# Quantised x through 8-bit integers and a reordered last product in a fused vision-transformer kernel

## The chip, the cores and the metric

The kernel runs on one core of a Trainium2 chip. The metric is the device time in microseconds (us) of one execution. Inside the core five engines work side by side, each with its own instruction stream: TensorE (PE in the profile; its weight loads are PEld), VectorE (DVE), ScalarE (ACT), GpSimd (POOL), and SyncE (SP), which here issues DMA transfers. They synchronise by semaphores: an instruction can wait until a semaphore has reached a value, and increments another when it is done.

## What is computed

The input is x, 16 sequences of 256 tokens with 256 features. Three blocks follow one another.

```python
h = token_mixer(x)                      # exp weights over tokens, sigmoid gate, LayerNorm
h = h + differential_attention(layernorm(h))
h = h + ffn(layernorm(h))

def ffn(x):                             # x: [16, 256, 256], I = 704
    xq   = fake_quant(x, clip_x)        # clip(round(x / s), -128, 127) * s, s from max|x| of the whole tensor
    gate = xq @ quant(w_gate).T         # [.., 704]
    up   = xq @ quant(w_up).T
    h    = fake_quant(silu(gate) * up, clip_down)   # again one scale for the whole tensor
    return h @ quant(w_down).T          # [.., 256]
```

The two scales of `fake_quant` are maxima over the whole tensor. So the feed-forward block (ffn) can't begin before all of its input exists, and its last product can't begin before all of `silu(gate) * up` exists. Integers up to 128 are exact in bf16, so the products run on bf16 operands that hold the integers, and the scales are multiplied in afterwards.

## The kernel before, in words

**Stages.** Mixer and attention run over the 16 sequences, interleaved by hand-written orders (`FIRST_FILLS`, `FILLS`, `LAST_FILLS`), and end at about 570 us of the trace. They leave `x2t`, the normalised input of the ffn in f32, features on partitions, [128, 2, 4096], and `hall`, the residual. The change doesn't touch them. The ffn block is a second part of the program with its own streams (lines 2178 to 2507). It works in NC = 8 chunks of CH = 512 tokens.

**First products.** For each chunk c there are NI = 6 tiles of 128 hidden features (the last has 64). TensorE makes gate and up of a tile (two matmuls each, line 2430) into one of three PSUM buffers, so a tile reuses what the tile three before it used. Per chunk the other engines do this, each in the order written out in its stream:

- ScalarE: for each tile the silu of gate (line 2249); for odd tiles also `ups`, the scaled copy of up (line 2255); after tile 3 comes `round_x(c + 2)` (line 2238), which works for the chunk after next. A silu of tile t waits until the product of tile t - 3 is made, because `sil` has three buffers. The silu of tile 3 so waits for VectorE's product of tile 0.
- VectorE: the product silu * up of the even tiles 0, 2 and 4 (line 2328). After tile 0 comes `quantise(c + 1)` (lines 2306 and 2309), after tile 2 the maximum over half a chunk of `hid` for the chunk before, and after tile 4 that of this chunk (`largest`, line 2319).
- GpSimd: the product of the odd tiles 1, 3 and 5 (line 2226), and a clearing of 64 rows of `hid` (line 2230).

**Rounding of x.** A float is rounded to an integer by adding MAGIC = 1.5 * 2^23. ScalarE writes x * inv + MAGIC back into `x2t` in f32 (`round_x`, with two operands of one value per partition, the scale `inv` and the bias `magic`). VectorE then takes the maximum with MAGIC - 128 and subtracts MAGIC, writing bf16 (line 2306), waits for itself, and takes the minimum with 127 in place (line 2309). Chunk 0 has its first step done by VectorE in the stage before.

**Last products.** When the maximum over all of `hid` is known, it is turned into a scale through TensorE. `hid` is then quantised in the same manner, two chunks first in smaller pieces (lines 2347 and 2350), the others whole (lines 2384 and 2387). For chunk c TensorE does `down(c)` (line 2468: 12 matmuls of 512 columns), ScalarE scales the result into `dts` (line 2278), TensorE transposes it with 8 transposes in `turn_down(c)` (line 2480), VectorE adds the residual (`finish`, line 2403), and SyncE sends 512 KB out (line 2499). `turn_down(c - 1)` stands behind `down(c)` in TensorE's stream. The last chunk, 7, is done in two halves of 256 tokens: 2 x 12 matmuls of 256 columns, two scalings (line 2269), 2 x 4 transposes, two residual additions (line 2398), and two transfers of 256 KB (line 2503).

```python
                    down(NC - 1, 2)
                    turn_down(NC - 2)
                    turn_down(NC - 1, 2)
```

Of the kernel before, what the change touches and what calls it, by code (L numbers as in the profile page):

```python
# [5 lines left out]
ALU = mybir.AluOpType  # L6
ACT = mybir.ActivationFunctionType
AX = mybir.AxisListType
F32 = mybir.dt.float32
BF16 = mybir.dt.bfloat16  # L10
U8 = mybir.dt.uint8
# [2 lines left out]
P = 128  # L14
# [4 lines left out]
NK = E // P  # L19
# [9 lines left out]
NI = (I + P - 1) // P  # L29
PARTS = [(0, 2), (2, NI)]  # L30
ROWS = [min(P, I - P * t) for t in range(NI)]
CH = 512
NC = NB * L // CH
# [172 lines left out]
def build(nc, xt, xn, wa, ba, ob, wbt, maskt, outw, lng, lnb, wq, wk, wv, wo, nw, bo, dwt,  # L206
# [3 lines left out]
    with ExitStack() as keep:  # L210
        def sem(name):
            return keep.enter_context(nc.semaphore(name))

        def kept(name, shape, dt=F32):
            return keep.enter_context(nc.sbuf_tensor(name, shape, dt))
# [4 lines left out]
        x2t = kept("x2t", [P, NK, NB * L])  # L220
# [3 lines left out]
        wdt = kept("wdt", [P, NI, E], BF16)  # L224
# [8 lines left out]
        inv = kept("inv", [P, 2])  # L233
        magic = kept("magic", [P, 1])
# [16 lines left out]
        F = {n: sem("ffn_" + n) for n in """constants inverse_ready top_ready top_turned top_found top_spread scale_ready  # L251
            x_magic x_floor xq_ready gate_done up_done silu_done ups_ready even_ready odd_ready hid_max chain
            tile_magic tile_floor tile_ready rest_magic first_clamp hq_ready down_done scaled down_turned out_ready""".split()}
# [10 lines left out]
        with ExitStack() as work:  # L264
            def sb(name, shape, dt=F32):
                return work.enter_context(nc.sbuf_tensor(name, shape, dt))
# [1908 lines left out]
        with ExitStack() as ffn:  # L2175
# [2 lines left out]

            hid = sb("hid", [P, NI, NB * L])
            xq = sb("xq", [P, NK, NB * L], BF16)  # L2180
            sil = sb("sil", [P, 3, CH])
            ups = sb("ups", [P, NI // 2, CH])
            hmx = sb("hmx", [P, 2, NC])
# [3 lines left out]
            hq = x2flat[:, 0:NI * CH].bitcast(BF16).rearrange("p (s t l) -> p s t l", s=2, t=NI)  # L2187
# [6 lines left out]
            dnt = [banks[:, 2 * par:2 * par + 2, :] for par in range(2)]  # L2194
# [18 lines left out]
            def cols(c):  # L2213
                return slice(c * CH, (c + 1) * CH)

            with nc.Block() as block:
# [16 lines left out]
                @block.scalar  # L2233
                def _(act):
                    act.wait_ge(F["inverse_ready"], 1)
                    def round_x(c):
                        v = x2t[:, :, cols(c)]
                        nc.scalar.activation(v, v, ACT.Identity, bias=magic[:], scale=inv[:, 0:1]  # L2238
                                             ).then_inc(F["x_magic"], 1)

                    round_x(1)
                    act.wait_ge(F["scale_ready"], 1)
                    for c in range(NC):
                        for t in range(NI):
                            r = ROWS[t]
                            act.wait_ge(F["gate_done"], ntile(c, t) + 1)
                            if c > 0 or t >= 3:
                                made(act, c, t - 3)
                            nc.scalar.activation(sil[0:r, t % 3, :], gup[0:r, t % 3, 0, :], ACT.Silu,  # L2249
                                                 scale=sga[0:r, 0, t:t + 1]).then_inc(F["silu_done"], 1)  # L2250
                            if t % 2:
                                act.wait_ge(F["up_done"], ntile(c, t) + 1)
                                if c > 0:
                                    made(act, c - 1, t)
                                nc.scalar.activation(ups[0:r, t // 2, :], gup[0:r, t % 3, 1, :], ACT.Copy,  # L2255
                                                     scale=sga[0:r, 1, t:t + 1]).then_inc(F["ups_ready"], 1)
                            if c < NC - 2 and t == 3:
                                round_x(c + 2)

                    def hid_magic(v, s):  # L2260
                        nc.scalar.activation(v, v, ACT.Identity, bias=magic[:], scale=inv[:, 1:2]).then_inc(s, 1)

                    def scale_last(h):
                        c = NC - 1
                        v = slice(h * L, (h + 1) * L)
                        act.wait_ge(F["down_done"], NC + h)
                        act.wait_ge(F["down_turned"], c - 1)
                        for k in range(NK):
                            last = nc.scalar.activation(dts[:, c % 2, k, v], dnt[(c + h) % 2][:, k, 0:L], ACT.Copy,
                                                        scale=sda[:, k:k + 1])  # L2270
                        last.then_inc(F["scaled"], 1)

                    def scale_down(c):
                        act.wait_ge(F["down_done"], c + 1)
                        if c >= 2:
                            act.wait_ge(F["down_turned"], c - 1)
                        for k in range(NK):
                            last = nc.scalar.activation(dts[:, c % 2, k, :], dnt[c % 2][:, k, :], ACT.Copy,
                                                        scale=sda[:, k:k + 1])
                        last.then_inc(F["scaled"], 1)  # L2280

                    act.wait_ge(F["inverse_ready"], 2)
                    for t in range(2, NI):
                        hid_magic(hid[:, t, cols(0)], F["tile_magic"])
                    hid_magic(hid[:, 2:NI, cols(1)], F["tile_magic"])
                    hid_magic(hid[:, :, cols(2)], F["rest_magic"])
                    act.wait_ge(F["scale_ready"], 2)
                    for c in range(NC - 1):
                        scale_down(c)
                        if c + 3 < NC:  # L2290
                            hid_magic(hid[:, :, cols(c + 3)], F["rest_magic"])
                    for h in range(2):
                        scale_last(h)

                @block.vector
                def _(ve):
# [6 lines left out]

                    def quantise(c):
                        ve.wait_ge(F["x_magic"], c + 1)
                        nc.vector.tensor_scalar(xq[:, :, cols(c)], x2t[:, :, cols(c)], MAGIC - QMAX - 1.0, MAGIC,  # L2306
                                                ALU.max, ALU.subtract).then_inc(F["x_floor"], 1)
                        ve.wait_ge(F["x_floor"], c + 1)
                        nc.vector.tensor_scalar(xq[:, :, cols(c)], xq[:, :, cols(c)], QMAX, None, ALU.min
                                                ).then_inc(F["xq_ready"], 1)  # L2310
# [12 lines left out]
                    for c in range(NC):  # L2323
                        for t in range(0, NI, 2):
                            r = ROWS[t]
# [88 lines left out]
                def _(pe):  # L2414
                    for _ in range(4):
                        nc.tensor.matmul(gup[:, 0, 0, :], wgt[:, 0, 0:P], wgt[:, 0, 0:L * 2], start=True, stop=True)
                    for c in range(NC):
                        pe.wait_ge(F["xq_ready"], c + 1)
                        for t in range(NI):
                            r = ROWS[t]  # L2420
# [36 lines left out]
                                                        hq[0:r, c, t, :], start=t == 0, stop=t == NI - 1)  # L2457
                        last.then_inc(F["down_done"], 1)

                    def down(c, halves=1):  # L2460
                        pe.wait_ge(F["hq_ready"], c - 1)
                        n = CH // halves
                        for h in range(halves):
                            pe.wait_ge(F["scaled"], c - 1 + h)
                            for k in range(NK):
                                for t in range(NI):
                                    r = ROWS[t]
                                    last = nc.tensor.matmul(dnt[(c + h) % 2][:, k, 0:n],  # L2468
                                                            wdt[0:r, t, k * P:(k + 1) * P], hq[0:r, c % 2, t, h * n:(h + 1) * n],
                                                            start=t == 0, stop=t == NI - 1)  # L2470
                            last.then_inc(F["down_done"], 1)

                    def turn_down(c, halves=1):
                        if c >= 2:
                            pe.wait_ge(F["out_ready"], c - 1)
                        for h in range(halves):
                            pe.wait_ge(F["scaled"], c + h + 1)
                            for q in range(h * TT // halves, (h + 1) * TT // halves):
                                for k in range(NK):
                                    last = nc.tensor.transpose(  # L2480
                                        dnp[c % 2][:, q // 2, (q % 2) * E + k * P:(q % 2) * E + (k + 1) * P],
                                        dts[:, c % 2, k, q * P:(q + 1) * P], ident[:])
                            last.then_inc(F["down_turned"], 1)
# [4 lines left out]
                    for c in range(2, NC - 1):  # L2488
                        down(c)
                        turn_down(c - 1)  # L2490
                    down(NC - 1, 2)
                    turn_down(NC - 2)
                    turn_down(NC - 1, 2)

                @block.sync
# [49 lines left out]
```

## Time and profile before

| what | us |
|---|---|
| median of 3 runs (lowest, highest) | 676.51 (676.33, 678.57) |
| the profiled execution, its own time | 680.21 |
| its span, first to last instruction | 678.4 |
| busy in the span: PE, DVE | 609.6, 539.1 |
| busy in the span: ACT, POOL | 390.0, 442.4 |
| ffn block, first to last instruction | about 106 (572.7 to 678.4) |

Times in rows are measured from the start of the span. In the timeline an instruction's end may lie up to 0.1 us behind the next one's start on the same engine, because neighbours overlap; the distance from start to start is what one costs in a full stream.

### The profile page before, as it was taken

What the parts mean: (1) busy time and instruction counts of PE and PEld (TensorE: products, weight loads), DVE (VectorE), ACT (ScalarE), POOL (GpSimd) and SP (SyncE); (2) the same over time, 40 slices, a digit from 0 to 9 for tenths busy, and PEclk for the clock granted to TensorE, in tenths of its full rate; (3) what the DMA queues carried; (4) which work ended last, traced back from release to release, by engine and by line L of the source; (5) the groups of instructions that cost most, each with busy time, mean ns of one, the idle gap of its engine ahead of it and who ended that gap; (6) DMA issues with size and microseconds to landing.
All of it is one profiled execution on the core that took longest, in us unless ns stands there. A gap on an engine that the chain in (4) does not pass through costs nothing. (4 is left out here: it accounts for less than half of the span.)

```text
span 678.4 us, 14381 instructions
## 1 busy us (share of the span) xinstructions
PE 609.6 (90%) x4549; PEld 371.7 (55%) x4549; DVE 539.1 (79%) x1003; ACT 390.0 (57%) x738; POOL 442.4 (65%) x540
## 2 busy tenths in 40 slices
PE   5276889999999999999999999999998996888896
PEld 3153656565767666666657676666654543222243
DVE  2867487887888797979888887979877745899885
ACT  1541346554655556555556555565546554998693
POOL 6225377786878878787968788787876682666100
PEclk9759699999999999999999999999999999999999
DMA  7407253635536272635355362726154300000024
GB/s 229 133 22 196 75 114 112 140 115 83 165 78 164 57 185 70 147 115 102 129 95 164 79 167 51 186 70 147 66 123 133 58 1 0 2 0 1 0 95 155
DMA packets 95479, 68.23 MB, mean 101 GB/s; under 512 B 5073, under 2 KB 95185, under 8 KB 95441
## 3 DMA queue, kind: packets, MB, share of 16 engines
q1 hardware_dynamic: 95440, 67.75, 38.5%
q8 instruction: 20, 0.33, 0.2%
q14 instruction: 19, 0.15, 0.1%
HBM read 38.11 MB, written 29.36 MB: 99 GB/s over the span
## 5 line engine op out<-in xcount | busy, mean ns | idle before, releaser
L1560 DVE TENSOR_REDUCE nm<-rg 128x2 f32<-128x512 f32 x256 | 165.1, 684 | 22.5 <-PE rg L502 20.6
L1198 ACT ACTIVATE pr<-ex 128x512 f32<-128x512 f32 x256 | 138.5, 593 | 71.9 <-PE ex L502 69.2
L1974 POOL TENSOR_TENSOR pair<-pr 128x1024 f32<-128x1024 f32 x64 | 151.1, 2360 | 7.6 <-ACT pr L1198 7.4
L502 PE MATMUL rg<-kst,qst 96*128 96x256 bf16 x512 | 92.7, 279 | 10.2 <-DVE nm L1560 6.7
L502 PE MATMUL ex<-qst,kst 98*128 98x256 bf16 x512 | 78.7, 273 | 1.1 <-ACT pr L1198 0.6
L502 PE MATMUL osum<-pr,vs 128*32 128x256 f32 x1024 | 75.3, 388 | 1.6 <-DVE tt L1588 1.6
L502 PEld LDWEIGHTS rg<-kst,qst 96*128 96x128 bf16 x512 | 37.8, 98 | 64.8 <-DVE nm L1560 42.4
L502 PE MATMUL gen<-ewt,ekv 128*128 128x256 f32 x256 | 63.2, 392 | 0.1
L502 PEld LDWEIGHTS ex<-qst,kst 98*128 98x128 bf16 x512 | 44.9, 97 | 25.0 <-issue 11.1
L1600 DVE RECIPROCAL yw<-yw 128x256 f32<-128x256 f32 x32 | 56.1, 1753 | 1.1
L1999 POOL TENSOR_TENSOR spl<-rest,spl 128x512 bf16<-128x512 f32 x32 | 37.1, 1159 | 29.2 <-ACT spl L1261 28.7
L502 PEld LDWEIGHTS gen<-ewt,ekv 128*128 128x128 f32 x256 | 47.1, 193 | 12.2 <-issue 5.0
L1944 POOL TENSOR_SCALAR var<-mv 128x2 f32<-128x2 f32 x48 | 9.3, 194 | 66.2 <-DVE mv L1552 64.7
L2226 POOL TENSOR_TENSOR hid<-ups,sil 128x512 f32<-128x512 f32 (+1 forms) x24 | 30.7, 1281 | 22.5 <-ACT ups L2255 22.3
L502 PEld LDWEIGHTS osum<-pr,vs 128*32 128x32 f32 x1024 | 23.9, 108 | 27.9 <-issue 20.2
L1225 ACT ACTIVATE mrow<-rg 16x256 bf16<-16x256 bf16 x32 | 11.9, 371 | 47.3 <-PE rg L549 47.3
L1611 DVE TENSOR_TENSOR rest<-gen,spl 128x512 f32<-128x512 f32 x32 | 22.0, 686 | 20.8 <-ACT spl L1256 20.8
L502 PE MATMUL osum<-pair,ones 128*32 128x256 f32 x512 | 38.1, 386 | 0.0
L505 PE MATMUL gen<-ident,x 128*128 128x128 f32 x128 | 20.9, 287 | 18.1 <-issue 14.0
L1933 POOL TENSOR_TENSOR rst<-var,expo 128x2 f32<-128x2 f32 x48 | 34.5, 719 | 4.0
L502 PE MATMUL gen<-ows,yt 128*128 128x256 f32 x128 | 32.1, 395 | 4.2 <-DVE yt L1603 4.1
L2430 PE MATMUL banks<-xq,wut 128*128 128x512 bf16 (+1 forms) x96 | 28.8, 382 | 7.3 <-DVE hid L2328 7.1
(165 smaller groups left out, 1250.3 us busy)
## 6 DMA issues: line engine op xcount, KB each, us to landing
split_scratch<-spl SPq DMA_DIRECT2D x32, 384.0 KB, 2.9
qst<-split_scratch SPq DMA_DIRECT2D x32, 384.0 KB, 5.8
kst<-split_scratch SPq DMA_DIRECT2D x32, 384.0 KB, 7.2
split_scratch<-spl SPq DMA_DIRECT2D x32, 256.0 KB, 2.7
xts<-in_xt SPq DMA_DIRECT2D x16, 256.0 KB, 2.8
xns<-in_xn SPq DMA_DIRECT2D x16, 256.0 KB, 3.1
split_scratch<-spl SPq DMA_DIRECT2D x32, 128.0 KB, 2.0
out_h<-x2t SPq DMA_DIRECT2D x7, 512.0 KB, 2.9
```

The source lines that it names most:

```text
L502: return nc.tensor.matmul(o, a, b, start=start, stop=stop)
L505: return nc.tensor.transpose(o, a, ident[:])
L1198: nc.scalar.activation(pr[:, u % 4, 2 * half:2 * half + 2, :], ex[:, half, :], ACT.Exp, scale=float(FH) ** -0.5).then_inc(S["exp_done"], 1)
L1225: nc.scalar.activation(mrow[:, g, :], rgh[0:2 * SLOTS, n % 2, 0:L], ACT.Copy).then_inc(S["row_copied"], 1)
L1560: nc.vector.tensor_reduce(nm[:, b[1] % 2, j // 4 % 2, c:c + 2], rg[:, n % 2, :].rearrange("p (s k) -> p s k", s=2), AX.X, ALU.max, negate= ...
L1600: link(nc.vector.reciprocal(yw[:, c, :], yw[:, c, :]))
L1611: nc.vector.tensor_tensor(rest[:, side, :], gen[:, bank, :], spl[:, side, 0, :], ALU.subtract).then_inc(S["qk_rest"], 1)
L1933: nc.gpsimd.tensor_tensor(dst, src, expo[:], ALU.pow).then_inc(s, 1)
L1974: nc.gpsimd.tensor_tensor(ps2[:, m % 2], pr[:, 2 * m % 4], pr[:, 2 * m % 4 + 1], ALU.add).then_inc(S["pair_ready"], 1)
L1999: nc.gpsimd.tensor_tensor(spl[:, side, 2, :], rest[:, side, :], spl[:, side, 1, :], ALU.subtract).then_inc(S["qk_split"], 1)
L2226: nc.gpsimd.tensor_tensor(hid[0:r, t, cols(c)], ups[0:r, t // 2, :], sil[0:r, t % 3, :], ALU.mult).then_inc(F["odd_ready"], 1)
L2430: last_mm = nc.tensor.matmul(gup[0:r, t % 3, n, :], w[:, k, t * P:t * P + r], xq[:, k, cols(c)], start=k == 0, stop=k == NK - 1)
```

## The change

x is no longer rounded with MAGIC after chunk 0. ScalarE multiplies by `inv` and writes 8-bit integers into a new double buffer `xi`; the conversion of the write rounds and clips. VectorE copies them to bf16. Because `xi` has two buffers, `round_x(c)` waits until `quantise(c - 2)` is done. In TensorE's stream, `down` does one half per call, and the second half of the last chunk moves behind `turn_down(NC - 2)`.

```diff
+I8 = mybir.dt.int8
...
+            xi = sb("xi", [P, 2, NK, CH], I8)
...
                     def round_x(c):
-                        v = x2t[:, :, cols(c)]
-                        nc.scalar.activation(v, v, ACT.Identity, bias=magic[:], scale=inv[:, 0:1]
+                        if c >= 2:
+                            act.wait_ge(F["xq_ready"], c - 1)
+                        nc.scalar.activation(xi[:, c % 2], x2t[:, :, cols(c)], ACT.Copy, scale=inv[:, 0:1]
                                              ).then_inc(F["x_magic"], 1)
...
                     def quantise(c):
                         ve.wait_ge(F["x_magic"], c + 1)
+                        if c > 0:
+                            nc.vector.tensor_copy(xq[:, :, cols(c)], xi[:, c % 2]).then_inc(F["xq_ready"], 1)
+                            return
                         nc.vector.tensor_scalar(xq[:, :, cols(c)], x2t[:, :, cols(c)], MAGIC - QMAX - 1.0, MAGIC,
                                                 ALU.max, ALU.subtract).then_inc(F["x_floor"], 1)
...
-                    def down(c, halves=1):
-                        pe.wait_ge(F["hq_ready"], c - 1)
+                    def down(c, h=0, halves=1):
                         n = CH // halves
-                        for h in range(halves):
-                            pe.wait_ge(F["scaled"], c - 1 + h)
-                            for k in range(NK):
-                                for t in range(NI):
...
+                        if h == 0:
+                            pe.wait_ge(F["hq_ready"], c - 1)
+                        pe.wait_ge(F["scaled"], c - 1 + h)
+                        for k in range(NK):
+                            for t in range(NI):
...
-                    down(NC - 1, 2)
+                    down(NC - 1, 0, 2)
                     turn_down(NC - 2)
+                    down(NC - 1, 1, 2)
                     turn_down(NC - 1, 2)
```

## Rows read from the trace of the kernel before

**Rows 1.** Busy time by stretch, two chunks: PE, PEld, DVE, ACT, POOL; PEclk, DMA, GB/s.
```profile
591.27:597.99 6.72, 5.93 (x25) 1.99 (x24) 6.68 (x8) 6.28 (x11) 4.22 (x4) 1.00 0.00 0
597.99:604.87 6.88, 5.94 (x25) 1.99 (x24) 6.84 (x8) 6.59 (x11) 4.43 (x5) 1.00 0.00 0
```

**Rows 2.** Timeline of VectorE in chunk 2: start us, us, engine, line, operation.
```profile
591.27 0.74 DVE L2328 SCALAR_TENSOR_TENSOR hid<-banks,sga,sil 128x512 f32<-128x512 f32 x1
591.93 1.05 DVE L2306 TENSOR_SCALAR xq<-x2t 128x1024 bf16<-128x1024 f32 x1
593.01 0.43 DVE L2309 TENSOR_SCALAR xq<-xq 128x1024 bf16<-128x1024 bf16 x1
593.35 0.74 DVE L2328 SCALAR_TENSOR_TENSOR hid<-banks,sga,sil 128x512 f32<-128x512 f32 x1
594.01 1.74 DVE L2319 TENSOR_REDUCE hmx<-hid 128x1 f32<-128x1536 f32 x1
```

**Rows 3.** Timeline of GpSimd, product of tile 1 in chunks 1 and 2.
```profile
583.44 1.27 POOL L2226 TENSOR_TENSOR hid<-ups,sil 128x512 f32<-128x512 f32 x1 [0.38 <-ACT ups L2255]
...
591.16 1.27 POOL L2226 TENSOR_TENSOR hid<-ups,sil 128x512 f32<-128x512 f32 x1 [0.98 <-ACT ups L2255]
```

**Rows 4.** Timeline of ScalarE from the silu of tile 3 to the next.
```profile
592.10 0.69 ACT L2249 ACTIVATE sil<-banks,sga 128x512 f32<-128x512 f32 x1 [0.44 <-DVE hid L2328]
...
593.29 1.23 ACT L2238 ACTIVATE x2t<-x2t,magic,inv 128x1024 f32<-128x1024 f32 x1
594.43 1.24 ACT L2249 ACTIVATE sil<-banks,sga 128x512 f32<-128x512 f32 x2
...
597.85 0.69 ACT L2249 ACTIVATE sil<-banks,sga 128x512 f32<-128x512 f32 x1
598.83 0.69 ACT L2249 ACTIVATE sil<-banks,sga 128x512 f32<-128x512 f32 x1 [0.29 <-DVE hid L2328]
```

**Rows 5.** Timeline of VectorE in chunk 1, the rounding of chunk 2.
```profile
583.61 1.66 DVE L2306 TENSOR_SCALAR xq<-x2t 128x1024 bf16<-128x1024 f32 x1
585.30 1.42 DVE L2309 TENSOR_SCALAR xq<-xq 128x1024 bf16<-128x1024 bf16 x1
586.63 0.74 DVE L2328 SCALAR_TENSOR_TENSOR hid<-banks,sga,sil 128x512 f32<-128x512 f32 x1
```

**Rows 6.** Groups by shape, whole trace: busy us, mean ns, idle before.
```profile
L2347 DVE TENSOR_SCALAR x2t<-hid 128x1024 bf16<-128x1024 f32 x1 | 0.7, 695 | 0.0
L2403 DVE TENSOR_TENSOR x2t<-banks,hall 128x1024 f32<-128x1024 f32 x7 | 8.6, 1225 | 5.5 <-PE banks L2480 5.3
L1247 ACT ACTIVATE eq<-rg,bkq 128x512 f32<-128x512 f32 x16 | 11.0, 686 | 3.0 <-PE rg L502 3.0
L1233 ACT ACTIVATE ekv<-rg 128x512 f32<-128x512 f32 x16 | 9.5, 594 | 13.8 <-PE rg L502 13.0
```

**Rows 7.** Timeline of the end, by engine.
```profile
667.67 3.53 PE L2468 MATMUL banks<-x2t,wdt 128*128 128x256 bf16 x24
671.12 1.97 PE L2480 MATMUL banks<-ident,x2t 128*128 128x128 f32 x16
...
671.23 0.84 ACT L2269 ACTIVATE x2t<-banks,sda 128x256 f32<-128x256 f32 x2 [0.89 <-PE banks L2468]
...
672.25 1.22 DVE L2403 TENSOR_TENSOR x2t<-banks,hall 128x1024 f32<-128x1024 f32 x1 [3.38 <-PE banks L2480]
673.39 1.28 DVE L2398 TENSOR_TENSOR x2t<-banks,hall 128x512 f32<-128x512 f32 x2
...
673.50 0.37 SPq L2499 DMA_DIRECT2D out_h<-x2t  x1
...
674.70 0.77 SPq L2503 DMA_DIRECT2D out_h<-x2t  x1
```

**Rows 8.** DMA issues at 668.90 and at 674.70: KB each, us to landing.
```profile
out_h<-x2t SPq DMA_DIRECT2D x1, 512.0 KB, 3.0
...
out_h<-x2t SPq DMA_DIRECT2D x1, 256.0 KB, 3.3
```

More of the change, by code:

```diff
@@ L2458, in down_tiles @@
                         last.then_inc(F["down_done"], 1)
-                    def down(c, halves=1):
-                        pe.wait_ge(F["hq_ready"], c - 1)
+                    def down(c, h=0, halves=1):
                         n = CH // halves
-                        for h in range(halves):
-                            pe.wait_ge(F["scaled"], c - 1 + h)
-                            for k in range(NK):
-                                for t in range(NI):
[L2467 to L2471, printed above, removed]
+                        if h == 0:
[3 more added lines that the diff above has]
+                            for t in range(NI):
+                                r = ROWS[t]
+                                last = nc.tensor.matmul(dnt[(c + h) % 2][:, k, 0:n],
+                                                        wdt[0:r, t, k * P:(k + 1) * P], hq[0:r, c % 2, t, h * n:(h + 1) * n],
+                                                        start=t == 0, stop=t == NI - 1)
+                        last.then_inc(F["down_done"], 1)
                     def turn_down(c, halves=1):
```

## The prediction

> **What bounds the kernel now.** I read first the page's slices, then busy time by stretch over the ffn block, then the timelines of its chunks and of its end. The change lies in two stages only: the loop of the first products (572.7 to 632.5 us) and the end (from 667.7). In the loop, see VectorE: it is busy 6.68 of 6.72 us in chunk 2 and 6.84 of 6.88 in chunk 3, while ScalarE has 6.28 and 6.59, and TensorE 5.93 [rows 1]. The timeline confirms it: VectorE's instructions follow each other without a gap [rows 2], and ScalarE shows one wait per chunk, for VectorE's product of tile 0 [rows 4]. So VectorE is the bound, but ScalarE stands close behind: from its silu of tile 3 (592.10) to its silu of tile 2 in the next chunk (597.85) plus 0.57 for that one is 6.32 us without a wait [rows 4]. At the end, see a chain: last products, transposes, residual additions, transfers [rows 7].
>
> **How a chunk's length comes about.** Rounding one chunk of x costs VectorE 591.93 to 593.35, 1.42 us [rows 2]. Its first pass took 1.05 us, though the same kind and shape took 0.695 at line 2347, where GpSimd was idle [rows 6]. GpSimd's product of tile 1 ran from 591.16 to 592.43 [rows 3], and the pass ended at 592.98, 0.55 behind it: VectorE stood still until GpSimd was done. In chunk 1 the same is seen larger: 1.66 us for a pass that starts at 583.61 with a GpSimd product running until 584.71, again ending 0.56 behind it; then the second pass met the next GpSimd product (1.42 in place of 0.43) [rows 3, 5]. So a chunk is the time r from its tile-0 product to GpSimd's end (592.43 - 591.27 = 1.16), plus 0.92 (the rest of the two passes, until 593.35), plus 4.64 for two products at 0.66 and two maxima at 1.66, start to start [rows 2, 3]: 6.72. GpSimd's end hangs on ScalarE, whose round without a wait I put at 6.33: where ScalarE had to wait long for VectorE, its `ups` of tile 1 was early against VectorE, and r is short. Written out, r = 1.71 - w, where w is ScalarE's wait in that chunk, and the next w is this chunk's length - 6.33. Two neighbouring chunks then sum to 1.71 + 0.92 + 4.64 + 6.33 = 13.60, which is 6.72 + 6.88 [rows 1]. The alternation of the rows comes out, so I trust this form for the change.
>
> **The change in the loop.** (a) The second pass goes: 0.92 becomes 0.47 (0.55 for the copy behind GpSimd's end, less 0.08 overlap with the next instruction, which no longer waits for VectorE itself). (b) The copy's own speed is in no row, since nothing reads 8-bit data here. Bounds: 0.43 us as bf16 to bf16 [rows 2], 1.2 us at one element per cycle (line 2403) [rows 6]; I take 0.695, the row nearest in kind (f32 to bf16, one source, both ends in SBUF), with the wait for GpSimd kept. (c) ScalarE's rounding loses its bias operand. A bias costs 686 - 594 = 92 ns between two exponentials of one shape [rows 6]: 6.33 becomes 6.24. That its write of 8 bits costs the same is an assumption; bounds are a gain of 0.1 and a doubling of the 1.14 us (start to start, 593.29 to 594.43 [rows 4]). (d) The added wait of `round_x(c + 2)` is for `quantise(c)`, done in the chunk before, so it never holds; behind it would stand the silu of tile 4, for which TensorE, VectorE and GpSimd wait. Two chunks then sum to 1.71 + 0.47 + 4.64 + 6.24 = 13.06, or 6.53 in place of 6.80 each. From chunk 2's first product to chunk 7's there are five chunks: 5 x 0.27 = 1.35 us. Chunk 1 gives more, for its one copy ends before the second GpSimd product can get in its way: start 583.52 (0.09 earlier by (c), since in chunk 0 VectorE waits for the silu of tile 4 behind the rounding), GpSimd's end 584.62, next product 584.62 + 0.47 = 585.09 in place of 586.63 [rows 3, 5]: 1.54. In chunk 0 VectorE has slack. Chunk 7 has no rounding and only moves. Loop: 2.9, by the phase of the alternation up to 3.1; I take 3.0 us.
>
> What no row shows is which mode the copy gets. The Trainium skill, Vector Engine (DVE) Microarchitecture Reference, section 5.1, lets a cast between SBUF tensors run two elements per cycle on both ports whatever the type, but pairs elements only where all types have 2 bytes; by it the copy is (b)'s middle value and the forecast stands, with pairs as for bf16 the loop would give 3.8. The page SBUF — State Buffer, practical consequences, speaks against the change: a two-port instruction that starts second is blocked for the whole GpSimd instruction, so shortening the copy is not worth its full length; the trace agrees (1.05 and 1.66 us where 0.695 was the bare cost).
>
> **The change at the end.** TensorE's 24 matmuls start at 667.67 and the transposes at 671.12: a half is 1.73 us; 8 transposes 0.99 [rows 7]. After: first half until 669.40, transposes of chunk 6 until 670.40, so VectorE adds chunk 6 at 670.53 in place of 672.25, and its transfer is issued 1.25 later, at 671.78 in place of 673.50. What `turn_down(6)` waits for (the scaling of chunk 6, `out_ready` 5) is done by then. The second half ends at 672.13, the moved transposes' 1.0 us later than before; ScalarE scales it 672.24 to 673.08 (0.84); meanwhile TensorE turns the first half, VectorE adds it at about 672.75 and it is issued at 673.46. Then four transposes until 673.60, the last addition at 673.70, issued at 674.37, 0.33 earlier than 674.70. The larger part is in the transfers: alone, 512 KB land in 3.0 us; before, three transfers (1 MB) were issued within 1.2 us and the last landed at 674.70 + 3.3 = 678.0, 4.5 after the first issue [rows 7, 8]. So the second 512 KB cost 1.5, 256 KB cost 0.75, and 256 KB alone should take 3.0 - 0.75 = 2.25. Now the three are 1.7 and 0.9 apart: 674.37 + 2.25 = 676.6 for 678.0, a gain of 1.4. Bounds: 0.3 (issue alone) and 1.5.
>
> **The sum.** 3.0 + 1.4 = 4.4 us. The profiled execution took 680.21 (span 678.4 and 1.8 around it), 3.7 more than the median of 676.51, which I take as a constant in both kernels: 675.8 for a profiled execution, 672.1 for the median.
>
> **Rivals.**
> - The copy runs at one element per cycle (1.14 us start to start) and doesn't wait for GpSimd. A chunk is 0.66 + 1.14 + 4.64 = 6.44, above ScalarE's 6.24: five times 0.36 is 1.8; chunk 1 gives 586.63 - 584.66 = 2.0; with 1.4 at the end 5.2: 671.3. For it: no 8-bit source is seen at speed. Against: line 2347 converts at two per cycle.
> - ScalarE becomes the bound since an 8-bit write is slow. At double cost (+1.07) its round is 7.31: four chunks 29.2 and about 6.0 for chunk 6, which has no rounding, against 33.94 before: +1.3; chunk 0 +1.0, chunk 1 -1.3, the end -1.4: 676.1. Only the closeness of 6.33 to 6.72 speaks for it.
> - The small terms fall short: no gain by the bias (0.3 in all), and the last transfer lands only 0.6 earlier: 3.3 in all, 673.2.
> - Slower: VectorE reads bytes at less than one per cycle, so that it stays the bound. With a copy of y us the five chunks, chunk 1 and the end sum to 6y - 12.0 us; it is even from y = 2.0 (two cycles per element). At three cycles, 3.2 us: +7.2, 683.7. For it speaks only that no row has such a source; against it, that the one-source conversion of line 2347 and the two-source addition of line 2403 both keep to one cycle per element or better [rows 6].
>
> **How the numbers follow.** Forecast 0.55, one per cycle 0.16, slow 8-bit write 0.07, small terms short 0.18, slower 0.04. Runs of this kernel differ by about 0.3%, so under 0.5% (3.4 us) is no change: the limit is 673.1. The forecast's own spread is 1 us either way and leaves a tenth above the limit; the third rival counts as no change, the fourth mostly so: faster 0.66, same 0.30, slower 0.04. The range takes the copy's lower bound (0.43: 671.3), one per cycle and a us of noise below, 670.2, and the short terms and part of the slow write above, 674.9.
>
> **What would show it.** In the profile after: one VectorE instruction per rounding, 0.7 us where GpSimd is idle and ending 0.55 behind GpSimd otherwise (rival one: 1.13 everywhere); ScalarE's rounding at 1.14 us duration; two neighbouring chunks of 13.06 us; VectorE still without gaps, ScalarE with waits down to none in every other chunk; chunk 6's transfer issued 2.6 us ahead of the last one in place of 1.2, which lands in 2.3. I am wrong if the loop's two chunks sum to 13.4 or more, or if the end saves less than 0.6.

## The result and the profile after

The changed kernel takes 673.95 us (median of 18 runs, 671.86 to 677.45) against 677.77 us of the kernel before, measured beside it (18 runs, 675.71 to 680.38): a ratio of 0.9945 with a 95% interval of 0.9931 to 0.9959, or 3.8 us less. The forecast was 4.4 us less. The profiled execution has a span of 670.0 us for 678.4; more than half of that difference lies outside the change, since the ffn block begins at 568.17 for 572.76 although nothing ahead of it was changed. In the 14 profiles of this study the block begins at 568.2 to 573.1 us, in no order that follows the edits. So stages are compared from the first rounding of x on, in the profile, and whole kernels by their medians.

Busy time by stretch, kernel before (columns: PE, PEld, DVE, ACT, POOL; PEclk, DMA share, GB/s): chunks 0 and 1, chunks 2 to 6, chunk 7 with the last maxima, from there to the last products of chunk 7, the end.

```profile
572.76:591.27 18.51, 15.36 (x66) 5.63 (x66) 14.59 (x16) 16.24 (x25) 9.67 (x10) 1.00 0.01 2
591.27:625.21 33.94, 29.68 (x121) 9.92 (x120) 33.77 (x36) 31.36 (x50) 21.66 (x21) 1.00 0.00 1
625.21:632.58 7.37, 6.82 (x30) 2.54 (x28) 7.13 (x7) 3.52 (x6) 3.70 (x3) 1.00 0.00 0
632.58:667.67 35.09, 31.72 (x145) 13.17 (x145) 31.32 (x42) 30.20 (x25) 0.00 (x0) 0.95 0.23 76
667.67:678.40 10.73, 5.42 (x40) 3.72 (x40) 3.62 (x4) 1.90 (x5) 0.00 (x0) 0.90 0.44 147
```

The same five stretches of the changed kernel:

```profile
568.17:585.14 16.97, 15.19 (x65) 5.72 (x66) 12.37 (x13) 15.50 (x25) 9.14 (x9) 1.00 0.01 2
585.14:617.82 32.68, 29.10 (x122) 9.92 (x120) 32.68 (x32) 31.25 (x51) 21.76 (x21) 1.00 0.00 1
617.82:625.18 7.36, 6.81 (x30) 2.54 (x28) 7.12 (x7) 3.51 (x6) 3.69 (x3) 1.00 0.00 0
625.18:660.63 35.45, 31.61 (x144) 13.14 (x145) 31.32 (x42) 30.20 (x25) 0.00 (x0) 0.95 0.22 75
660.63:670.00 9.37, 5.69 (x40) 3.74 (x40) 3.82 (x4) 1.91 (x5) 0.00 (x0) 0.98 0.50 168
```

Read the first number behind each stretch, its length: 1.54 us less in chunks 0 and 1, 1.26 in chunks 2 to 6, nothing in chunk 7, 0.36 more in the fourth stretch, 1.36 less at the end. Together 3.8 us, which is also what the medians say; that the two agree to 0.1 us is in part luck, for the fourth stretch moves by up to 1.6 us without any edit, as shown below. The span is printed to 0.1 us, so the length of the last stretch and every sum are good to 0.05 us. VectorE fills chunks 2 to 6 without a gap (32.68 of 32.68); before, 33.77 of 33.94, the rest being the 0.03 us between the two passes of each rounding.

How the rounding looks on VectorE after the change, in the timeline of chunks 0 to 3 (start, duration; the counterpart of [rows 2, 5]):

```profile
571.89 0.68 DVE L2310 CAST xq<-xi 128x1024 bf16<-128x1024 int8 x1
...
579.30 1.28 DVE L2310 CAST xq<-xi 128x1024 bf16<-128x1024 int8 x1
580.50 0.74 DVE L2334 SCALAR_TENSOR_TENSOR hid<-banks,sga,sil 128x512 f32<-128x512 f32 x1
...
585.80 1.35 DVE L2310 CAST xq<-xi 128x1024 bf16<-128x1024 int8 x1
587.07 0.74 DVE L2334 SCALAR_TENSOR_TENSOR hid<-banks,sga,sil 128x512 f32<-128x512 f32 x1
...
592.37 1.26 DVE L2310 CAST xq<-xi 128x1024 bf16<-128x1024 int8 x1
```

GpSimd's product of tile 1 beside it, in chunks 1 and 2 (the counterpart of [rows 3]), and ScalarE's rounding in chunk 3 (of [rows 4]):

```profile
578.76 1.27 POOL L2228 TENSOR_TENSOR hid<-ups,sil 128x512 f32<-128x512 f32 x1 [0.39 <-ACT ups L2258]
585.33 1.26 POOL L2228 TENSOR_TENSOR hid<-ups,sil 128x512 f32<-128x512 f32 x1 [0.39 <-ACT ups L2258]
...
592.54 0.69 ACT L2252 ACTIVATE sil<-banks,sga 128x512 f32<-128x512 f32 x1 [0.23 <-DVE hid L2334]
593.15 0.69 ACT L2258 ACTIVATE ups<-banks,sga 128x512 f32<-128x512 f32 x1
593.73 1.14 ACT L2241 ACTIVATE xi<-x2t,inv 128x1024 int8<-128x1024 f32 x1
```

The copy takes 0.68 us where GpSimd is idle (chunk 0). Elsewhere it starts beside a GpSimd product and ends 0.55 us behind it: in chunk 1 GpSimd ends at 578.76 + 1.27 = 580.03, the copy at 580.58; in chunk 2 at 586.59 and 587.15. ScalarE's rounding went from 1.23 to 1.14 us. The end, by engine (the counterpart of [rows 7]):

```profile
660.63 1.80 PE L2474 MATMUL banks<-x2t,wdt 128*128 128x256 bf16 x12
662.36 1.09 PE L2486 MATMUL banks<-ident,x2t 128*128 128x128 f32 x8
663.29 1.79 PE L2474 MATMUL banks<-x2t,wdt 128*128 128x256 bf16 x12
...
666.70 0.69 DVE L2404 TENSOR_TENSOR x2t<-banks,hall 128x512 f32<-128x512 f32 x1 [0.21 <-PE banks L2486]
...
664.74 0.37 SPq L2506 DMA_DIRECT2D out_h<-x2t  x1
...
667.42 0.37 SPq L2510 DMA_DIRECT2D out_h<-x2t  x1
```

And the DMA issue of that last transfer (KB, us to landing; the counterpart of [rows 8]):

```profile
out_h<-x2t SPq DMA_DIRECT2D x1, 256.0 KB, 2.2
```

The transfers of chunk 6 and of the last half are now issued 2.68 us apart instead of 1.20, and the last lands 2.2 us after its issue, not 3.3. It is so in all 14 profiles: 3.3 us in the 5 with the old order, 2.2 us in the 9 with the new one.

### The profile page after: what moved, and what is told of

It reads as the page before. It is cut to its first block and busy times, and to the rows that moved or that the text cites. A ratio compares the mean times of both kernels' runs of the same rounds, so it can differ in the third digit from the quotient of the medians.

```text
span 670.0 us, 14374 instructions
## 1 busy us (share of the span) xinstructions
PE 606.3 (90%) x4549; PEld 370.6 (55%) x4549; DVE 535.6 (80%) x996; ACT 389.0 (58%) x738; POOL 441.6 (66%) x540
## 5 line engine op out<-in xcount | busy, mean ns | idle before, releaser
L503 PE MATMUL gen<-x1t,wqs 128*128 128x256 f32 x128 | 33.7, 409 | 0.1
```

The costliest lines, as they stand in the source:

```text
L503: return nc.tensor.matmul(o, a, b, start=start, stop=stop)
```

## The experiments

All edits are small, and each run was compared with the kernel before on its own chip. The table gives for each profile the length of the five stretches above, their sum, and the ratio of the times with its interval. Differences of under 0.1 us in the columns "end" and "sum" are rounding of the span.

| run | chunks 0, 1 | 2 to 6 | 7 | fourth | end | sum | ratio of times |
|---|---|---|---|---|---|---|---|
| before | 18.51 | 33.94 | 7.37 | 35.09 | 10.73 | 105.6 | 1 |
| changed | 16.97 | 32.68 | 7.36 | 35.45 | 9.37 | 101.8 | 0.9945 (0.9931 to 0.9959) |
| changed, again | 16.97 | 32.65 | 7.37 | 35.73 | 9.42 | 102.1 | 0.9946 (0.9926 to 0.9966) |
| 8-bit rounding only | 16.96 | 32.66 | 7.36 | 35.45 | 10.79 | 103.2 | 0.9956 (0.9933 to 0.9980) |
| order of the end only | 18.51 | 33.92 | 7.36 | 34.12 | 9.39 | 103.3 | 0.9976 (0.9956 to 0.9996) |
| 8 bits, two passes | 18.41 | 33.75 | 7.36 | 35.71 | 9.37 | 104.6 | 0.9965 (0.9943 to 0.9987) |
| copy ahead, after product 4 | 17.84 | 32.39 | 7.75 | 35.71 | 9.38 | 103.1 | 0.9937 (0.9905 to 0.9968) |
| floats ahead, after product 4 | 20.46 | 37.76 | 7.75 | 34.12 | 10.79 | 110.9 | 1.0081 (1.0054 to 1.0108) |
| extra matmuls | 16.96 | 32.66 | 7.36 | 34.13 | 9.45 | 100.6 | 0.9921 (0.9896 to 0.9945) |
| copy ahead + extra matmuls | 17.84 | 32.38 | 7.77 | 34.12 | 9.43 | 101.5 | 0.9946 (0.9927 to 0.9966) |
| copy after the maximum | 16.46 | 30.73 | 7.39 | 35.09 | 9.38 | 99.1 | 0.9912 (0.9886 to 0.9938) |
| the same + extra matmuls | 16.46 | 30.72 | 7.39 | 34.12 | 9.47 | 98.2 | 0.9898 (0.9873 to 0.9923) |
| floats after the maximum | 18.20 | 33.31 | 7.76 | 35.75 | 10.79 | 105.8 | 0.9996 (0.9980 to 1.0012) |
| before + extra matmuls | 18.52 | 33.92 | 7.36 | 34.12 | 10.75 | 104.7 | 0.9992 (0.9975 to 1.0008) |

### One half of the change at a time

The 8-bit rounding, with the old order at the end:

```diff
                     down(NC - 1, 0, 2)
-                    turn_down(NC - 2)
                     down(NC - 1, 1, 2)
+                    turn_down(NC - 2)
```

> The 8-bit rounding alone, with TensorE's last products in the old order. My theory: the loop of the first products keeps its whole saving of 2.8 us (two neighbouring chunks sum to 13.06 us, the rounding of chunk 2 in chunk 1 costs VectorE about 1.2 us in place of 3.0), the end is as before (last transfer lands 3.3 us after its issue): 2.4 to 2.8 us less than before, ratio 0.9960. Rival, the end carried most of it: less than 1.5 us saved.

The kernel before with only the new order at the end:

```diff
-                    down(NC - 1, 2)
+                    down(NC - 1, 0, 2)
                     turn_down(NC - 2)
+                    down(NC - 1, 1, 2)
```

> The new order of the last products alone, x rounded as before. My theory: 1.4 us less, of which 0.3 from the earlier last addition and 1.1 from the last transfer landing in 2.2 us in place of 3.3 because it no longer queues behind 768 KB; ratio 0.998. Rival, only the chain of instructions counts: 0.3 us, not to be seen in the times, and the last transfer still lands in 3 us.

Measured: ratios 0.9956 and 0.9976. The first half alone has the whole saving of the loop and none of the end (10.79), the second alone the saving of the end (9.39) and none of the loop. The two don't touch each other: 2.84 us of the loop and 1.34 of the end, by the profiles. Both rivals fall there (that the end carried most of it, and that only the chain of instructions counts). The times agree with that but resolve it poorly: the two intervals overlap, and the medians of the second run and of the kernel before, 676.44 and 676.96, are only 0.5 us apart. (The ratio isn't the quotient of the medians.)

### What saves time in the loop: the second pass

```diff
                         if c > 0:
-                            nc.vector.tensor_copy(xq[:, :, cols(c)], xi[:, c % 2]).then_inc(F["xq_ready"], 1)
-                            return
-                        nc.vector.tensor_scalar(...)
+                            nc.vector.tensor_copy(xq[:, :, cols(c)], xi[:, c % 2]).then_inc(F["x_floor"], 1)
+                        else:
+                            nc.vector.tensor_scalar(...)
                         ve.wait_ge(F["x_floor"], c + 1)
                         nc.vector.tensor_scalar(xq[:, :, cols(c)], xq[:, :, cols(c)], QMAX, None, ALU.min
```

> As the changed kernel, but VectorE follows the copy by the old minimum with 127 in place, so its second pass is back while ScalarE's cheaper 8-bit rounding stays. My theory (the second pass is the loop's gain, the missing bias gives 0.09 per two chunks): two neighbouring chunks sum to 13.5 us, chunk 1 again loses 1.5 us to the second GpSimd product, the loop saves only 0.1 to 0.4 us, the whole 1.6 us with the end; ratio 0.9975. Rival (what helps is that ScalarE no longer writes f32 into x2t, or its shorter instruction): the loop still saves 2 us or more, ratio 0.995.

The rounding in chunk 1, timeline of VectorE in this run:

```profile
579.65 1.66 DVE L2310 CAST xq<-xi 128x1024 bf16<-128x1024 int8 x1
581.34 1.41 DVE L2315 TENSOR_SCALAR xq<-xq 128x1024 bf16<-128x1024 bf16 x1
```

Chunk 1 is back at 1.66 and 1.41 us, as in [rows 5], and chunks alternate between 6.72 and 6.80 us: 13.52 for two. The loop saves 0.30 us, about what the missing bias is worth (0.09 for every two chunks). Beside GpSimd the copy is no cheaper than the first pass had been. The saving is the second pass, and in chunk 1 the second meeting with GpSimd.

### Where the copy stands: after the product of tile 4

```diff
-                            if t == 0 and c < NC - 1:
-                                quantise(c + 1)
+                            if t == 0 and c == 0:
+                                quantise(1)
+                            if t == 4 and c < NC - 2:
+                                quantise(c + 2)
```

> As the changed kernel, but the copy for chunk c + 2 stands after VectorE's product of tile 4 in chunk c, where GpSimd is mostly idle, instead of after tile 0 for chunk c + 1. My theory (half of the copy's 1.3 us is waiting for GpSimd's product of tile 1, and ScalarE is the next bound at 6.24 us): the copy takes 0.7 us, a chunk with rounding takes 6.24 to 6.3 us, ScalarE shows no wait for VectorE, 2.4 us less than the changed kernel and 6.2 less than before; ratio 0.991. Rival (the copy is slow of itself, or TensorE is the next bound): the copy still takes 1.2 us or chunks stay at 6.5 us, ratio 0.9945.

> The kernel before with its two-pass rounding in floats, only moved: chunk c + 2 after VectorE's product of tile 4 in chunk c. My theory (most of the two passes' cost is waiting for GpSimd): if neither pass meets GpSimd's product of tile 5 the passes take 0.7 and 0.4 us, a chunk takes 6.35 us, bound by ScalarE's 6.33, and the loop saves about 3.5 us without any 8-bit integers, ratio 0.995. If GpSimd's product of tile 5 gets in between the two passes, the second takes 1.3 to 1.6 us and the gain is under 1 us, ratio 0.999. Rival (waiting for GpSimd isn't the cost): no change.

The copy does take 0.68 us there, so the waiting for GpSimd is a matter of its place. But chunks with rounding take 6.77 us in place of the expected 6.24, and the loop is 1.0 us longer than the changed kernel's, where 2.4 less was expected. The timeline of one chunk in the run with the copy ahead, VectorE and ScalarE:

```profile
598.38 0.69 ACT L2252 ACTIVATE sil<-banks,sga 128x512 f32<-128x512 f32 x1 [0.44 <-DVE hid L2334]
598.86 1.74 DVE L2325 TENSOR_REDUCE hmx<-hid 128x1 f32<-128x1536 f32 x1
...
600.61 1.24 ACT L2252 ACTIVATE sil<-banks,sga 128x512 f32<-128x512 f32 x2
...
601.38 0.75 DVE L2334 SCALAR_TENSOR_TENSOR hid<-banks,sga,sil 128x512 f32<-128x512 f32 x1 [0.79 <-ACT sil L2252]
...
602.05 0.68 DVE L2310 CAST xq<-xi 128x1024 bf16<-128x1024 int8 x1
...
602.65 1.75 DVE L2325 TENSOR_REDUCE hmx<-hid 128x1 f32<-128x1536 f32 x1
```

VectorE waits 0.79 us for ScalarE's silu of tile 4, and then ScalarE waits 0.44 for VectorE's product of tile 0: neither engine is full, a ring through both sets the pace. It runs from the silu of tile 3 over the rounding to the silu of tile 4 (2.23 + 0.77 us), then over product 4, copy, maximum and product 0 (0.67 + 0.60 + 1.67 + 0.84) back to the silu of tile 3: 6.78. I had priced each engine's round but not this ring.

With the float rounding at the same place the loop is 6.2 us longer than before; the sum shows 5.2, because its fourth stretch came out 1.0 shorter, and the medians 6.3. GpSimd's product of tile 5 gets in between the two passes, and the second ends 0.29 us behind it:

```profile
613.40 0.68 DVE L2306 TENSOR_SCALAR xq<-x2t 128x1024 bf16<-128x1024 f32 x1
613.91 1.29 POOL L2226 TENSOR_TENSOR hid<-ups,sil 64x512 f32<-64x512 f32 x1 [1.06 <-ACT ups L2255]
614.12 1.37 DVE L2309 TENSOR_SCALAR xq<-xq 128x1024 bf16<-128x1024 bf16 x1
```

From pass one to the maximum it is 2.01 us in place of 0.60; the ring is 6.78 + 1.41 + 0.09 for the bias = 8.28, and four of the five chunks from 1 to 5 take 8.27 or 8.28 (chunk 2 takes 7.64). TensorE's granted clock also fell twice in this loop, in chunks 2 and 4, but that isn't the cause: chunks 3 and 5 take 8.28 us at full clock. The collision was foreseen, but its price put too low (under 1 us gained, not 6 lost), again because the ring was missing from the sum.

### Where the copy stands: after the maximum

VectorE's idle 0.79 us lies between its maximum at tile 2 and the product of tile 4.

```diff
                             if t == 2 and c > 0:
                                 largest(c - 1, 1)
+                            if t == 2 and c < NC - 2:
+                                quantise(c + 2)
```

(`quantise` after tile 0 again only in chunk 0.)

> As the changed kernel, but the copy for chunk c + 2 stands after VectorE's maximum at tile 2 of chunk c, in front of the product of tile 4. Theory from the copy-ahead run: there a chunk was the ring ups 3, rounding, silu 4, product 4, copy, maximum, product 0, silu 3 (0.60 + 0.59 + 1.04 + 0.77 + 0.67 + 0.60 + 1.67 + 0.84 = 6.78 us), with VectorE idle 0.79 us for silu 4. Moved into that idle time, the copy waits for GpSimd's product of tile 3 (its end is 2.63 after the silu of tile 3 starts) and ends 3.18 after it, the product of tile 4 starts at 3.10 and the chunk is 3.10 + 3.16 = 6.26 us, about ScalarE's own 6.24. Loop 2.2 us shorter than the changed kernel's, 6.0 less than before in all, ratio 0.991. Rival (ScalarE's round or TensorE has another cost that the copy-ahead run hid): chunks stay at 6.5 or above, ratio 0.9945.

> The kernel before, its float rounding in two passes at the same place, after the maximum at tile 2. Theory: the first pass waits for GpSimd's product of tile 3 and the second adds 0.4, so the product of tile 4 starts 3.55 after the silu of tile 3 and a chunk is 6.7 us, next to nothing less than 6.80: without the one-pass rounding the place gains nothing in steady state; chunk 1 still gains its 1.5 us. Loop 1.5 to 2.5 less than before, ratio 0.997. Rival (the place alone is the gain): chunks of 6.3 us, ratio 0.994.

Two chunks of the run with the 8-bit copy, timeline of VectorE:

```profile
590.65 0.68 DVE L2310 CAST xq<-xi 128x1024 bf16<-128x1024 int8 x1
591.26 0.74 DVE L2334 SCALAR_TENSOR_TENSOR hid<-banks,sga,sil 128x512 f32<-128x512 f32 x1
591.92 1.74 DVE L2325 TENSOR_REDUCE hmx<-hid 128x1 f32<-128x1536 f32 x1
593.58 0.74 DVE L2334 SCALAR_TENSOR_TENSOR hid<-banks,sga,sil 128x512 f32<-128x512 f32 x1
594.59 0.75 DVE L2334 SCALAR_TENSOR_TENSOR hid<-banks,sga,sil 128x512 f32<-128x512 f32 x1 [0.27 <-ACT sil L2252]
```

Chunks 1 to 5 take 6.26 or 6.27 us, the sum over both engines had given 6.26; the copy takes 0.68, no longer than without GpSimd. The expectation had it wait for GpSimd's product of tile 3, and the times don't tell whether it does: it starts 0.14 us before that product ends (589.51 + 1.28 = 590.79) and ends 0.54 us behind it, as a waiting copy does, but a copy of 0.68 us would end there without waiting too. GpSimd pays a little for it: its clearing of 64 rows, which starts at 590.85 while the copy runs, takes 0.95 us there in place of 0.52.

What bounds the loop has changed with the place. Busy time of chunks 2 to 6 in this run:

```profile
587.31:618.04 30.73, 27.98 (x117) 10.33 (x119) 29.35 (x30) 30.58 (x50) 23.43 (x21) 1.00 0.00 1
```

ScalarE is busy 30.58 of 30.73 us, and VectorE now waits 0.27 us per chunk for a silu: ScalarE is the bound, within 0.02 us of the 6.24 that its round had been put at.

The loop is 2.4 us shorter than in the changed kernel (expected 2.2), the ratio 0.9912. Not all of it is the shorter chunk: since every rounding stands one chunk earlier, chunk 6 has none and takes 5.66 us in place of 6.57, 0.9 of the 2.4 us. With the float rounding at this place chunks 1 to 5 take 7.0 us (expected 6.7), longer than before in steady state (6.80). The loop gains 0.55 us in all (expected 1.5 to 2.5), because chunk 1 no longer has the second meeting and chunk 6 has no rounding, and the ratio is 0.9996 (expected 0.997), no change. There VectorE starts its first pass 0.23 us late, waiting for ScalarE's rounding, and the second takes 0.71 us in place of 0.43 and ends 0.28 us behind GpSimd's clearing. So this place pays only together with the one-pass rounding.

### The stretch in between

The changed kernel lost 0.36 us in the fourth stretch, and run again 0.64, though no edit reaches it. So the loss doesn't belong to the change. The stretch takes one of a few lengths, 34.12, 35.09, 35.45 or about 35.7 us. The rows of TensorE's clock differ: a mean of 1.00 in the profiles with 34.12, and 3.4 us at half speed (1.2 GHz for 2.4) in each of the others. The length goes with where these 3.4 us begin: 9.5 us behind the end of the last maximum in the two profiles with 35.09, 10.4 in the two with 35.45, 10.9 to 11.4 in the four with about 35.7. In the timeline of the changed kernel TensorE waits 1.38 and 0.83 us for the quantised chunk 1; the clock falls during the second wait, and the matmuls behind it run at half the rate:

```profile
634.28 1.04 PE L2462 MATMUL banks<-x2t,wdt 128*128 128x512 bf16 x4 [1.38 <-DVE x2t L2356]
636.15 3.32 PE L2462 MATMUL banks<-x2t,wdt 128*128 128x512 bf16 x8 [0.83 <-DVE x2t L2356]
```

Three runs put matmuls nobody reads into these two waits, on the changed kernel, on the one with the copy ahead, on the one with the copy after the maximum; a fourth on the kernel before:

```diff
                             elif t in (0, 2):
+                                for _ in range(6 if t == 0 else 3):
+                                    nc.tensor.matmul(banks[:, 7, :], wgt[:, 0, 0:P], xq[:, 0, cols(0)],
+                                                     start=True, stop=True)
                                 pe.wait_ge(F["tile_ready"], NI + t // 2 + 1)
```

> As the changed kernel, with 9 matmuls whose result nobody reads in TensorE's two waits for the quantised chunk 1 (6 before its tile 0, 3 before its tile 2). Theory: the granted clock falls to half after the idle stretch of 1.4 us there, and the 8 matmuls and 8 transposes of chunk 1 take 4.3 us in place of 2.7; with TensorE kept busy the clock stays at 1.00 through this stage and 1.4 us are saved against the changed kernel, 5.2 against before, ratio 0.9925. Rival: the clock falls anyway, or VectorE's rounding sets the pace: no change against the changed kernel, ratio 0.9945.

> The copy moved ahead and the 9 extra matmuls together, on top of the change. If both act in their own stages they add: 3.8 + 2.4 + 1.4 = 7.6 us less than before, ratio 0.989. If one of them does nothing, 5.2 to 6.2 us.

> The kernel with the copy after the maximum, and in addition the 9 unread matmuls in TensorE's two waits. Both act in their own stages: the loop as in the run without them, the stretch from the loop's end to the last products 34.1 us with a granted clock of 1.00 throughout in place of 35.5 with 3 us at half. 7.4 us less than before, ratio 0.989.

> The kernel before with nothing but the 9 unread matmuls in TensorE's two waits for chunk 1. If they keep the granted clock up (so far the stretch from the loop's end to the last products had 3 us or more at half clock in 8 of 10 profiles without them and in none of 3 with them), this profile shows 34.1 us and a clock of 1.00 there, and the median is 0.8 to 1.5 us less, ratio 0.998. Rival (the three were chance): a stretch of 35 to 35.8 us with 3 us at half clock, no change.

> The changed kernel unchanged, for comparison on the same chip as the other runs of this call. The loop saves 2.8 us and the end 1.4 as in its first profile. If the 0.35 us that the first profile lost between the two stages is where TensorE's low granted clock happens to end, this stretch (from the end of the loop's last maximum to the last products of chunk 7) comes out at another length than 35.5 us; if it belongs to the change, it is 35.5 again.

The same place in the run on the changed kernel:

```profile
636.57 1.47 PE L2461 MATMUL banks<-xq,wgt 128*128 128x512 bf16 x6
638.02 1.04 PE L2465 MATMUL banks<-x2t,wdt 128*128 128x512 bf16 x4
638.89 0.81 PE L2461 MATMUL banks<-xq,wgt 128*128 128x512 bf16 x3
639.88 2.00 PE L2465 MATMUL banks<-x2t,wdt 128*128 128x512 bf16 x8 [0.18 <-DVE x2t L2356]
```

and its fourth stretch:

```profile
628.92:663.05 34.13, 31.82 (x150) 13.68 (x154) 31.32 (x42) 29.87 (x25) 0.00 (x0) 1.00 0.23 78
```

The 8 matmuls take 2.00 us instead of 3.32. All 4 profiles with the extra matmuls show 34.12 or 34.13 us and a clock of 1.00. Of the 10 profiles without them 8 show the low clock and 2 don't: the run of the end alone and the one with the float rounding after product 4, which have the same two waits (1.38 and 0.82 us). If the matmuls did nothing, 4 of 4 without a fall would be the chance of 15 in 1001, about 1.5% (4 drawn from 14 profiles with 6 such); so that they keep the clock up is likely, not proven. In a profile the extra matmuls are worth 1.0 to 1.6 us where the clock would have fallen, and nothing where it wouldn't. In the times this doesn't stand out: on the kernel before the ratio is 0.9992 (0.9975 to 1.0008) where 0.998 was expected, and the intervals overlap on the changed kernel (0.9946 and 0.9921) and with the copy after the maximum (0.9912 and 0.9898). How often the clock falls there in unprofiled runs stays open. The copy ahead with extra matmuls came out at 0.9946: no better than the changed kernel, because the ring of that place makes its loop 1.0 us longer (57.99 us against 57.01). The expected 7.6 us were 4.1 in the sum of the stretches and 3.0 by the medians.

The lowest median is that of the changed kernel with the copy after the maximum and the extra matmuls (without them 671.44, not to be told apart): 671.14 us, a ratio of 0.9898 to the kernel before: the sum of its stretches is 7.4 us less, as expected, and the times say 6.6.

## Why the prediction was right, point by point

**What bounds the loop, and the form for a chunk.** Right. VectorE stayed the bound and full. Two neighbouring chunks were to sum to 13.06 us; they do: 6.57 + 6.49, then 6.56 + 6.49. That form had been fitted to the kernel before (13.60) and changed by two terms only, the second pass (0.45) and the bias (0.09). The run with two passes separates them: 13.52 with only ScalarE's shorter rounding, 13.51 by the form. Only the sum of two chunks is borne out. The form's wait of ScalarE was 0.1 us above the rows it came from (0.55 and 0.39, where [rows 4] show 0.44 and 0.29), which drops out of the sum.

**The speed of the copy.** The value taken, 0.695 us from line 2347, was measured as 0.68, and the wait for GpSimd stayed: the copy ends 0.55 us behind it. The rival of one element per cycle (1.13 us everywhere) falls. Here the rule of the Trainium skill (Vector Engine (DVE) Microarchitecture Reference, section 5.1) decided rightly between bounds that no row could close: by it a cast in SBUF runs at two elements per cycle whatever the type and is paired only with 2-byte types on both sides. The trace agrees: 0.68 us from 8 bits, beside 0.695 from f32 and 0.43 from bf16. The other rule of the Trainium skill (SBUF — State Buffer, practical consequences), that a two-port instruction that starts second is blocked for the whole GpSimd instruction, holds as well: 1.26 to 1.35 us beside GpSimd and 0.68 away from it.

**ScalarE's 8-bit write.** Assumed to cost nothing, and it costs nothing that shows. The rounding takes 1.14 us for 1.23, so the rival of a slow write falls, and the difference is the 0.09 us forecast for the missing bias. No run drops the bias without the 8-bit write, so how the 0.09 us divide between the two isn't shown.

**Chunk 1.** Forecast 1.54, measured 1.54, with one step wrong that didn't count. The copy of chunk 1 was to start 0.09 us earlier than the old first pass; measured from the block's start it starts 0.28 later (11.13 us for 10.85). Ahead of it VectorE's product of tile 4 in chunk 0 starts 0.29 us later (8.15 for 7.86), though the silu that it reads is made 0.09 earlier. The two lines, before and after:

```profile
580.62 0.75 DVE L2328 SCALAR_TENSOR_TENSOR hid<-banks,sga,sil 128x512 f32<-128x512 f32 x1 [2.11 <-ACT sil L2249]
...
576.32 0.75 DVE L2334 SCALAR_TENSOR_TENSOR hid<-banks,sga,sil 128x512 f32<-128x512 f32 x1 [2.39 <-PE banks L2436]
```

All four profiles with this rounding at this place have it, and its cause stays open. It cost nothing, because the copy waits for GpSimd, whose product did end 0.09 earlier, as forecast.

**Chunks 2 to 6.** Forecast 1.35 by the mean, up to 1.6 by the phase; measured 1.26. What failed is the phase, which was to add up to 0.2 us and took 0.1 away. Before, the five chunks began with a short one (6.72, 6.88, and so on: 33.94 for five times the mean of 6.80, 34.00); now they begin with a long one (6.57, 6.49, and so on: 32.68 for 32.65). Nor do ScalarE's waits go down to none in every other chunk, as the signs had it: the row above shows 0.23 in chunk 3, and it is 0.14 in chunk 2. The phase is 0.1 of the 0.2 us by which the loop's 3.0 were too many (2.80); the rest is the rounding up from 2.9.

**The end.** Forecast 1.4, measured 1.36, and right in both parts: the last issue 0.24 us earlier relative to the stage (6.79 after its first matmul, 7.03 before; forecast 0.33), and a landing in 2.2 us (forecast 2.25) for 3.3. The rival of small terms falls.

**What was missing** is the fourth stretch: no step of mine looked between the loop and the end, where the clock of TensorE moved the length by 1.0 to 1.6 us in 8 of 10 profiles, with no edit reaching it. It took 0.36 of the 4.2 us in this profile. The median before had also been taken from three runs (676.51); with 18 it is 677.77, so the forecast difference of 4.4 us stands against 3.8, and the forecast time of 672.1 against 673.95. The run spread I gave as 0.3% is 0.7% with more runs.

## What to carry to other kernels

Where instructions of one engine have to wait for those of another, as VectorE's rounding for GpSimd's product here, count the passes and ask where in the order they stand: one pass less saved 0.45 us in every two chunks and 1.5 in the chunk where both passes met GpSimd, a better place another 0.27 per chunk, and a bad place for two passes lost 6 us in the loop. When a step is moved between two engines that are nearly equally loaded, sum not only each engine's round but the ring that goes through both; its length (6.78 us here) is what a chunk takes if it is the longest. At the end of a kernel, spread the last output transfers: here the last 256 KB landed in 3.3 us with 768 KB issued in the 1.2 us before it, and in 2.2 us with 256 KB issued 0.9 and 512 KB 2.7 us before it. That the queue of transfers is the cause is the reading of these two cases; sizes and distances were not varied further.

## What the hardware showed that I had not expected

- TensorE's granted clock fell to half in the same stage in 8 of 10 profiles, 0.4 to 2.3 us after a wait of 1.38 us had ended, for 3.4 us, and cost 1.0 to 1.6 us. In 2 of the 10 it didn't fall behind the same wait. With 9 unread matmuls in the waits it stayed at 1.00 in 4 of 4.
- A GpSimd product that became ready while VectorE's first pass ran got ahead of the second pass, even where that was issued 0.04 us behind the first (614.12 behind 613.40 + 0.68). So two short passes in a row can cost much more than their work: 2.01 us there from start to start, where 0.68 and 0.43 us are their lengths without GpSimd.
